# Attention plus a mixture of experts on one core: gate and up projections with the weights stationary

## The edit

In the expert stage the gate and up weights become the stationary operand, so that the products come out with the hidden units on the partitions and the transpose hT falls away. As stationary weights they are read from one of four slots (`w_slot`), into which ScalarE copies the 128 x 512 weights of each block, at an address from a register. The hand-overs from TensorE to ScalarE and VectorE get four buffers (eight for `h_t` and, instead of 16, for `yb`). The routing weight is applied in ScalarE's copy of the result and no longer in VectorE's product; VectorE's `wh` and ScalarE's `hidden` copy go. In one turn TensorE does xT of n+2, gu of n and y of n-4; ScalarE does the result of n-5, the tanh of n and the weights of n+2. The loop has 16 rounds of 16 blocks.

```diff
-        yb_all = sb("yb_all", [P, 16, D])
+        NYB = 8
+        yb_all = sb("yb_all", [P, NYB, D])
...
+        NH_T = 8
+        h_t = [sb(f"h_t{i}", [P, P]) for i in range(NH_T)]
+        yb = [yb_all[:, i, :] for i in range(NYB)]
+        w_slot = [sb(f"w_slot{i}", [P, KC, 2 * HE]) for i in range(4)]
...
+        ps_gu = [ps_g[2], ps_av, ps_u[0][:, 0, :], ps_u[0][:, 1, :]]
...
-        BODY = 2 * NR
+        BODY = NR
...
+            def tanh(n, k):
                 act.wait_ge(gu_ps, n + 1)
+                if not (isinstance(n, int) and n < 4):
+                    act.wait_ge(gate_sb, n - 3)
+                nc.scalar.activation(tnh[k % 4][:], ps_gu[k % 4][:, 0:HE], ACT.Tanh, scale=0.5).then_inc(tanh_sb, 1)
+
+            def fetch(n, k, e):
+                if not (isinstance(n, int) and n < 4):
+                    act.wait_ge(gu_ps, n - 3)
+                nc.scalar.activation(w_slot[k % 4][:, :, :], w_gu[:, bass.ds(e, 1), :, :].rearrange("p o c n -> p (o c) n"),
+                                     ACT.Copy).then_inc(w_set, 1)
+
+            def result(n, k):
                 act.wait_ge(y_ps, n + 1)
...
+                nc.scalar.activation(yb[k % NYB][:], ps_y[k % 2][:, 0:D], ACT.Copy, scale=ent[k][:, 1:2].bitcast(F32)
+                                     ).then_inc(y_sb, 1)
+
+            def iterations(n0, count):
...
+                e = {0: expert_of(n0 + 2)} if ahead else {}
+                for k in range(count):
+                    n = n0 + k
+                    if not (isinstance(n, int) and n < 5):
+                        result(n - 5, (k - 5) % NR)
+                    tanh(n, k % NR)
+                    if k in ahead:
+                        fetch(n + 2, (k + 2) % NR, e[k])
+                    if k + 1 in ahead:
+                        e[k + 1] = expert_of(n + 3)
...
-                for c in range(KC):
-                    ins = nc.tensor.matmul(ps_gu[s][:, 0:2 * HE], x_t[s][:, c * P:(c + 1) * P],
-                                           w_gu[:, bass.ds(e, 1), c, :], start=(c == 0), stop=(c == KC - 1))
+                pe.wait_ge(w_set, n + 1)
+                if not (isinstance(n, int) and n < 4):
+                    pe.wait_ge(h_sb, n - 3)
+                for u in range(2):
+                    for c in range(KC):
+                        ins = nc.tensor.matmul(ps_gu[s][:, u * P:(u + 1) * P], w_slot[s][:, c, u * HE:(u + 1) * HE],
+                                               x_t[s][:, c * P:(c + 1) * P],
+                                               start=(u == 0 and c == 0), stop=(c == KC - 1), skip_group_check=True)
                 ins.then_inc(gu_ps, 1)
 
-            def hT(n, k, first):
-                s = k % 2
...
-                nc.tensor.transpose(ps_h[s][:, 0:P], hw[s][:], ident[:]).then_inc(ht_ps, 1)
...
+                    if not (isinstance(n, int) and n + 2 >= NBLOCK):
+                        xT(n + 2, (k + 2) % NR)
+                    e = None
+                    if not (isinstance(n, int) and n < 4):
+                        e = expert_of(n - 4)
+                    gu(n, k % NR)
+                    if e is not None:
+                        y(n - 4, (k - 4) % NR, e)
...
-                nc.vector.tensor_scalar(wh[s][:], ent[k][:, 1:2].bitcast(F32), 0.5, None, ALU.mult)
...
+                nc.vector.scalar_tensor_tensor(out=h_t[k % NH_T][:], in0=gt[s][:], scalar=0.5,
+                                               in1=ps_gu[k % 4][:, HE:2 * HE], op0=ALU.mult, op1=ALU.mult
                                                ).then_inc(h_sb, 1)
```

More of the change, by code:

```diff
@@ L1112, in phase_bc @@
         ent = [xg[i][:, D:ROW].bitcast(I32) for i in range(NR)]
-        x_t = [sb(f"x_t{i}", [P, D]) for i in range(2)]
-        tnh = [sb(f"tnh{i}", [P, HE]) for i in range(2)]
+        x_t = [sb(f"x_t{i}", [P, D]) for i in range(4)]
+        tnh = [sb(f"tnh{i}", [P, HE]) for i in range(4)]
         gt = [sb(f"gt{i}", [P, HE]) for i in range(2)]
[L1116 to L1121, removed]
+        NH_T = 8
+        h_t = [sb(f"h_t{i}", [P, P]) for i in range(NH_T)]
+        yb = [yb_all[:, i, :] for i in range(NYB)]
+        w_slot = [sb(f"w_slot{i}", [P, KC, 2 * HE]) for i in range(4)]
+        w_set = sem("w_set")
+        ps_x = [ps_g[0], ps_g[1]]
+        ps_gu = [ps_g[2], ps_av, ps_u[0][:, 0, :], ps_u[0][:, 1, :]]
         ps_y = [ps_u[1][:, i, :] for i in range(2)]
@@ L1128, in phase_bc @@
         y_out = [sem(f"y_out{i}") for i in range(NR)]
-        xt_ps, gu_ps, ht_ps, y_ps = sem("xt_ps"), sem("gu_ps"), sem("ht_ps"), sem("y_ps")
-        xt_sb, tanh_sb, gate_sb, h_sb, ht_sb, y_sb = [sem(n) for n in
-                                                      ("xt_sb", "tanh_sb", "gate_sb", "h_sb", "ht_sb", "y_sb")]
+        xt_ps, gu_ps, y_ps = sem("xt_ps"), sem("gu_ps"), sem("y_ps")
+        xt_sb, tanh_sb, gate_sb, h_sb, y_sb = [sem(n) for n in ("xt_sb", "tanh_sb", "gate_sb", "h_sb", "y_sb")]
         block = stack.enter_context(nc.Block())
-        BODY = 2 * NR
+        BODY = NR
         LOOPS = (NBLOCK - 2 * NR) // BODY
@@ L1143, in expert_loop @@
                     stage(i * BODY + NR + k, k % NR, False)
-                    if once and k == NR:
+                    if once and k == NR // 2:
                         once(i)
@@ L1178, in _, with expert_of @@
         def _(act):
-            def tanh(n, k, first):
-                s = k % 2
+            def expert_of(n):
+                return act.value_load(expert[0:1, bass.ds(n, 1)], min_val=0, max_val=E - 1)
+            def tanh(n, k):
                 act.wait_ge(gu_ps, n + 1)
[L1182 to L1191, removed]
@@ L1193, in result @@
-            def result(n, k, first):
-                s = k % 2
-                act.wait_ge(y_ps, n + 1)
[L1196 to L1215, removed]
-            with act.Fori(0, LOOPS) as i:
-                for k in range(BODY):
-                    iteration(i * BODY + 2 * NR + k, k % NR, False)
-            hidden(NBLOCK - 1, NR - 1, False)
@@ L1220, in _ @@
-            result(NBLOCK - 2, NR - 2, False)
-            result(NBLOCK - 1, NR - 1, False)
+                if not (isinstance(n, int) and n < 4):
[6 more added lines that the diff above has]
+                                     ACT.Copy).then_inc(w_set, 1)
@@ new lines, in result @@
+            def result(n, k):
+                act.wait_ge(y_ps, n + 1)
+                if not (isinstance(n, int) and n < NYB):
+                    kb = (k - NYB) % NR
+                    act.wait_ge(y_out[kb], (n - NYB - kb) * (16 // NR) + 16)
+                nc.scalar.activation(yb[k % NYB][:], ps_y[k % 2][:, 0:D], ACT.Copy, scale=ent[k][:, 1:2].bitcast(F32)
+                                     ).then_inc(y_sb, 1)
+            def iterations(n0, count):
+                last = n0 + count == NBLOCK if isinstance(n0, int) else False
+                ahead = [k for k in range(count) if not (last and k + 2 >= count)]
+                e = {0: expert_of(n0 + 2)} if ahead else {}
[8 more added lines that the diff above has]
+                        e[k + 1] = expert_of(n + 3)
@@ L1223, in _ @@
+            act.wait_ge(ready, 1)
+            for n in range(2):
+                fetch(n, n, expert_of(n))
+            iterations(0, NR)
+            with act.Fori(0, LOOPS) as i:
+                iterations(i * BODY + NR, BODY)
+            iterations(NBLOCK - NR, NR)
+            for n in range(NBLOCK - 5, NBLOCK):
+                result(n, n % NR)
         @block.gpsimd
@@ L1237, in scatter @@
                 pool.indirect_dma_start(y_dram[:, :], bass.IndirectOffsetOnAxis(ap=ent[k][:, 0:1], axis=0),
-                                        yb[k][:, :], None, bounds_check=TOKENS * TOPK - 1, oob_is_err=False
+                                        yb[k % NYB][:, :], None, bounds_check=TOKENS * TOPK - 1, oob_is_err=False
                                         ).then_inc(y_out[k], 16)
@@ L1256, in _, with xT @@
             pe.wait_ge(ready, 1)
-            def xT(n, k, first):
+            def xT(n, k):
                 s = k % 2
                 pe.wait_ge(block_in[k], (n - k) * (16 // NR) + 16)
-                if not (first and k < 2):
+                if not (isinstance(n, int) and n < 2):
                     pe.wait_ge(xt_sb, n - 1)
@@ L1268, in expert_of, with gu @@
                 return pe.value_load(expert[0:1, bass.ds(n, 1)], min_val=0, max_val=E - 1)
-            def gu(n, k, first, e):
-                s = k % 2
+            def gu(n, k):
+                s = k % 4
                 pe.wait_ge(xt_sb, n + 1)
-                for c in range(KC):
-                    ins = nc.tensor.matmul(ps_gu[s][:, 0:2 * HE], x_t[s][:, c * P:(c + 1) * P],
-                                           w_gu[:, bass.ds(e, 1), c, :], start=(c == 0), stop=(c == KC - 1))
+                pe.wait_ge(w_set, n + 1)
[6 more added lines that the diff above has]
```

(58 more changed lines are left out.)

## What the kernel has to compute

```python
def _L0_ffn_ref(x, router_w, router_bias, gate_w, up_w, down_w, sgate_w, sup_w, sdown_w):
    TOPK = 4
    flat = x.reshape(B * T, D)                               # 8192 x 256
    scores = softmax(flat @ router_w.T + router_bias)        # 32 experts
    topk_scores, topk_idx = jax.lax.top_k(scores, TOPK)
    topk_scores = topk_scores / jnp.clip(topk_scores.sum(-1, keepdims=True), 1e-12, None)
    h = silu(einsum('nd,ehd->neh', flat, gate_w)) * einsum('nd,ehd->neh', flat, up_w)   # hidden width 128
    expert_out = einsum('neh,edh->ned', h, down_w)
    sel = jnp.take_along_axis(expert_out, topk_idx[:, :, None], axis=1)
    out = (sel * topk_scores[:, :, None]).sum(axis=1)
    out = out + silu(flat @ sgate_w.T) * (flat @ sup_w.T) @ sdown_w.T
    return out.reshape(B, T, D)

xn = _layernorm(x)
x = x + attention(xn, Wq, Wk, Wv, Wo) + _L0_ffn_ref(xn, ...)
```

## Baseline

| what | us |
|---|---|
| time, median of 3 runs (2217.1 to 2221.19) | 2217.26 |
| time of the profiled execution | 2226.45 |
| span of its profile | 2224.6 |
| first tanh of the expert stage starts at | 1589.98 |
| last scatter of the expert stage starts at | 2089.71 |
| TensorE busy / ScalarE busy / VectorE busy, from 2000 to 2080 | 78.29 / 39.27 / 48.66 |
| granted TensorE clock, from 2000 to 2080 | 1.00 |

### Its profile

How to read it: one execution, slowest core, us unless ns; L and a number is a source line. 1 busy time by engine, 2 the same in 40 slices (tenths; PEclk the granted TensorE clock), 3 DMA queues, 4 the chain that set the end, 5 groups by cost and what they waited for, 6 DMA issues and landing times. The chain is left out here.

```text
span 2224.6 us, 40408 instructions
## 1 busy us (share of the span) xinstructions
PE 1860.1 (84%) x10417; PEld 1117.3 (50%) x10418; DVE 1387.9 (62%) x3462; ACT 803.2 (36%) x1667; POOL 705.8 (32%) x704
## 2 busy tenths in 40 slices
PE   5898998988989889998888988879699999999500
PEld 2354554445445444454444544444478878878400
DVE  5666667665676666767666676643466656656487
ACT  2334334343333334333343333423144444444200
POOL 5312314132131321313223142220255555555300
PEclk8999999998999899999999999886799999999755
DMA  6151542606235062450614516168555555555399
GB/s 137 48 108 28 114 52 72 105 20 123 38 86 97 27 119 33 97 93 31 119 29 100 83 42 114 22 130 212 156 170 170 170 161 170 168 155 171 99 352 330
DMA packets 171114, 253.03 MB, mean 114 GB/s; under 512 B 24757, under 2 KB 120894, under 8 KB 171072
## 3 DMA queue, kind: packets, MB, share of 16 engines
q1 hardware_dynamic: 123136, 164.14, 35.4%
q0 software_dynamic: 26112, 67.42, 8.5%
q10 hardware_dynamic: 21824, 20.98, 3.1%
HBM read 112.54 MB, written 92.70 MB: 92 GB/s over the span
## 5 line engine op out<-in xcount | busy, mean ns | idle before, releaser
L723 DVE TENSOR_REDUCE neg<-ps_u 128x2 f32<-128x768 f32 (+3 forms) x384 | 392.8, 1043 | 254.9 <-PE ps_u L974 159.7
L508 POOL DMA_INDIRECT values<-we_gu,slot x256 | 248.4, 970 | 754.6 <-ACT we_gu L580 542.7
L1237 POOL DMA_INDIRECT y_dram<-yb_all,xg x288 | 283.0, 983 | 235.5 <-issue 167.9
L1001 PE MATMUL ps_u<-q_st,k_st 50*128 50x512 f32 (+3 forms) x1024 | 172.5, 397 | 98.6 <-DVE neg L723 41.6
L954 PE MATMUL ps_g<-we_gu 128*128 128x512 f32 x512 | 250.2, 621 | 0.5
L970 PE MATMUL ps_u<-k_st,q_st 48*128 48x128 f32 (+3 forms) x1024 | 189.2, 407 | 49.2 <-DVE neg L723 24.3
L600 ACT ACTIVATE we_d<-ps_u 128x1024 f32<-128x1024 f32 x160 | 161.2, 1021 | 173.3 <-PE ps_u L1012 159.0
L600 ACT ACTIVATE probs<-ps_u 128x1024 f32<-128x1024 f32 x160 | 159.1, 1021 | 157.1 <-PE ps_u L1012 156.7
L970 PEld LDWEIGHTS ps_u<-k_st,q_st 48*128 48x128 f32 x1024 | 89.6, 192 | 190.7 <-issue 95.5
L1001 PEld LDWEIGHTS ps_u<-q_st,k_st 50*128 50x128 f32 x1024 | 89.7, 203 | 181.2 <-DVE neg L723 61.1
L1289 PE MATMUL ps_u<-we_d,h_t 128*128 x576 | 174.2, 384 | 0.0
(11 more groups left out here) (171 smaller groups left out, 2945.0 us busy)
## 6 DMA issues: line engine op xcount, KB each, us to landing
xg<-values SPq DMA_DIRECT2D x288, 129.0 KB
ys<-y_dram SPq DMA_DIRECT2D x64, 512.0 KB, 5.3
q_st<-we_gu SPq DMA_DIRECT2D x192, 128.0 KB, 4.3
k_st<-we_gu SPq DMA_DIRECT2D x192, 128.0 KB, 6.8
we_gu<-x SPq DMA_DIRECT2D x16, 512.0 KB
xres<-x SPq DMA_DIRECT2D x16, 512.0 KB
sum_dram<-osum SPq DMA_DIRECT2D x16, 512.0 KB
we_gu<-wgu_e ACTq DMA_DIRECT2D x16, 512.0 KB, 5.7
```

Of the source, the lines that this page charges most:

```text
L508: pool.indirect_dma_start(values[:, :], bass.IndirectOffsetOnAxis(ap=slot[:, k:k + 1], axis=0), xs[:, t % 2, j, :], None).then_inc(scatter ...
L723: nc.vector.tensor_reduce(neg[:, g % 2, i, :, k0:k0 + nk], ps[:, :, 0:nk * n].rearrange("p a (k n) -> p a k n", n=n), AX.X, ALU.max, negat ...
L1001: nc.tensor.matmul(ps[:, a, lo:lo + n], k_st[rows, h, kt * P:(kt + 1) * P], q_st[rows, h, kt * P:SEQ], start=(lo == 0), stop=False, skip_g ...
L1237: pool.indirect_dma_start(y_dram[:, :], bass.IndirectOffsetOnAxis(ap=ent[k][:, 0:1], axis=0), yb[k][:, :], None, bounds_check=TOKENS * TOP ...
```

## Timing with the edit

The edit cost 2.4% of the run time.

| what | before | after |
|---|---|---|
| time, median of 10 runs each (us) | 2217.18 (2211.24 to 2228.46) | 2274.09 (2259.56 to 2281.12) |
| ratio, with its 95% interval | | 1.0245 [1.022, 1.0271] |
| first tanh of the expert stage (us) | 1589.98 | 1581.79 |
| last scatter of the expert stage (us) | 2089.71 | 2134.77 |
| between the two (us) | 499.73 | 552.98 |

The stage is 53 us longer in the profiled executions, and the medians are 57 us apart: the loss lies in the expert stage. The mean block there takes 1.90 us instead of 1.72 (250 blocks in its middle).

What follows compares the result with a forecast made beforehand. TensorE was taken to bound the expert stage: 27 us saved over 288 blocks, with seams about cancelling (29 us against 27), takes 2217 us to 2192 us. The range was 2166 to 2220 us, with chance 0.76 of faster.

Steps and rivals of the forecast that it cites:

- Turns back to back on TensorE, 1.63 us a block before: Expert stage before: TensorE's matmuls start back to back inside a round, 1.63 us a block, 469 us for 288 blocks.
- The transpose falls away, eight short pairs take as long as four long ones, 1.53 to 1.54 us a block: TensorE, expert stage: hT's 0.11 us goes, gu stays as long, each pair costs a few ns; 1.53 to 1.54 us a block.
- The strongest rival: TensorE's gu: eight short pairs paced by 0.19 us weight loads, gu 1.52 us, about 2378 us; no separate chance, slower overall 0.15.
- 288 x 0.093 = 27 us saved: Expert stage on TensorE: 0.093 us less for each of 288 blocks, 27 us saved.
- ScalarE keeps the pace with the copy, if reading the expert's number costs little: ScalarE, expert stage: idle 0.70 us a block, loses the hidden copy, gets a 0.59 us weight copy, should keep pace.
- The reservation: ScalarE, expert stage: it keeps the pace only if reading the expert's number holds it up little; no size given.
- A seam costs 3 us before, as one row showed: Between loop rounds before: one row shows 2.45 us waiting for VectorE's copy, then gu at 2.07 us; 3 us a seam.
- Seams at 1.7 us, 17 for 9, so they cancel: Between loop rounds: 17 seams at 1.7 us instead of 9 at 3 us, 29 us against 27, about cancelling.
- The milder rival: Between loop rounds: seams stay at 3 us, 24 us more, which leaves 2214 us; no separate chance given.
- Four buffers cover a late ScalarE or VectorE: At the seams: four buffers should cover a late VectorE or ScalarE, so a seam is put at 1.7 us instead of 3.

## Review

### Why the forecast of a faster kernel was wrong

**Main cause.** The change was forecast to take 2217 us down to 2192, since it takes the transpose of the hidden values (0.11 us a block) off TensorE, which bounds the expert stage. It took 2274 us, 1.0245 times the time before [1.022, 1.0271]. The shorter turn was reached, and the loss comes with it: where TensorE takes about 1.52 to 1.55 us for a turn (its work for one block) instead of 1.63, its semaphore updates arrive late every few blocks, by 0.2 to 4.8 us in the kernel after (1.4 us in the median), and everything behind them waits. The run that bears it out left the transpose out of the old kernel and kept the rest of the old dataflow (weights moving, two buffers, no weight copies). Its undisturbed turn fell to 1.52 us, and the kernel became slower, 2254.77 against 2219.51 us (1.0156 [1.0132, 1.018]), with 90 late stretches (groups of updates over 0.15 us late) in 250 blocks, 102 us in all, where the kernel before has 14 with 19 us. The kernel after has 165 with 173 us. A turn that saves 0.085 us is paid with blocks of 2 us and more: 85 of 250 instead of 25.

**How it is read.** In the kernel after, TensorE starts a gate-and-up product at 1592.90 us and is through with it at 1593.96. It goes on in order with the next transposes at 1594.23 and the next product at 1594.45. But ScalarE's tanh of that product starts only at 1595.11, after 1.50 us with nothing to do, because the update of the semaphore came at 1595.086 and not at 1593.975. In the turn before, the tanh followed the end by 0.03 us. ScalarE's and VectorE's own updates stay on time (0.01 us).

**Point by point.**
- *Turns back to back on TensorE, 1.63 us a block before.* Right inside a round.
- *The transpose falls away, eight short pairs take as long as four long ones, 1.53 to 1.54 us a block.* Right for an undisturbed turn: 1.545 us, with 1.06 instead of 1.03 us for the gate-and-up product. The strongest rival, short pairs paced by a weight load of 0.19 us, which would have given 2378 us, did not come: eight pairs in 1.06 us, of which the last matmul itself is 0.28, leave 0.11 us from pair to pair. The Trainium skill ("TensorE: Matmul & The Clock Gate", Back-to-back issue gap) says that in a stream of such pairs load and matmul are pipelined, and gives about 81 ns a pair at 128 columns. The trace agrees that they are pipelined; its float32 pairs stand 112 ns apart, and the measurement decides.
- *288 x 0.093 = 27 us saved.* This step failed. It took the undisturbed turn for every turn outside the seams (the joints between two loop rounds) and put late updates at nothing. The mean block went from 1.724 to 1.905 us, and 288 x 0.18 = 52 us were lost.
- *ScalarE keeps the pace with the copy, if reading the expert's number costs little.* Right for the copy: 629 ns, and in the old kernel a copy of that size added to each block left the time as it was (0.9995 [0.998, 1.001]). The reservation mattered: with the copy always of one expert, so that ScalarE reads no number, the new kernel is at 1.0158 [1.0126, 1.0191] instead of 1.0245. Some 0.9 of the 2.45% go with those reads, though that run also copied the same weights each time, which may have a share. Most of the late stretches stay, 159 where the new kernel has 165.
- *A seam costs 3 us before, as one row showed: a gate-and-up product with 2.45 us of waiting, at 1968.24 us.* Misread, and this is where the forecast could have been saved. That row is the twelfth block behind the nearest loop branch ahead of it (1944.71 us). It is one of the old kernel's 14 late stretches: a product through at 1965.03 us, its tanh at 1968.50. That the product behind the wait takes 2.07 instead of 1.03 us goes with the granted clock: 0.52 from 1968 to 1970 us, so at the lower level (1.2 GHz) for most of that time, after TensorE had waited 2.45 us. A true seam there costs 2.1 us, with every recorded update on time. So the kind of wait that ate the gain already stood in the row that was read, under another name. But every kernel that was run has such a wait at this block (217 to 224 of 288) and at one other (119 to 123), so the row alone did not show that shorter turns would bring many.
- *Seams at 1.7 us, 17 for 9, so they cancel.* Not where the loss is: only 13 of the 85 long blocks stand among the first three turns of a round. With rounds of 32 blocks, and so the old number of seams, the new kernel is at 1.0234 [1.021, 1.0258], but that longer loop also brought code loads (60 packets instead of 22), so by itself it is no clean test. The milder rival, seams that stay at 3 us, would have given 2214 us and is far from the 2274 too.
- *Four buffers cover a late ScalarE or VectorE.* This step failed too. The change was described with four buffers for all that TensorE hands over, but only the gate-and-up product has them; the PSUM buffers of the transposed rows and of the result are still two each. And it was TensorE's own word that came late, by up to 4.8 us and thus three turns, and the next late stretch follows a few blocks on. With turns as short as before (the down product of block n-2 instead of n-4) the loss was larger, 1.0301 [1.0279, 1.0322], so the depth does help.

**What else was tried.** Gate and up as two wide matmuls in the new kernel brought nothing back (1.0248 [1.0215, 1.0281]). The same product as four narrow ones in the old kernel, at 1.655 us a turn, cost 0.84% and left 3 late stretches. So it is neither the shape of the matmuls nor the mere number of instructions: the slow one of the two records 53 a block, the other 63.

**What stays open.** Why the updates come late. Two things go with them. TensorE's late updates are let go mostly 42 to 43 ns apart. The Trainium skill ("TensorE: Matmul & The Clock Gate", The cost: per-tile semaphore tail) says that TensorE's increments are written one after the other and gives 26.3 ns for each. Here too they come one after the other, the step is longer, and a queue of two or three such steps is far from a microsecond. And SyncE is often held then: its register instructions, mostly under 0.16 us, take 0.69 to 0.72 us each at 1598.45, 1599.225 and 1600.696. Of the 95 that take 0.4 us or more in 250 blocks after, 75 touch a time in which an update is late, which is 47% of the time; the kernel before has 29, and only 6 of them do. Something shared by the engines' signals would fit, but no run here isolates it: a rate of recorded events by itself does not order the kernels, since the one with narrow matmuls has more than the slow one with wide ones. Eight additional increments a block on ScalarE and VectorE made the old kernel slower as well (1.023 [1.0189, 1.027]) with turns of 1.63 us, but they say little of signals: the longer loops brought 98 packets of code loads instead of 24, and pauses of 2.6 to 3.8 us behind the loop branches of these two engines. Code loads are not behind the late updates of the change: between 1680 and 2050 us there are none in the kernels before and after and in the old one without the transpose. The Trainium skill ("NOTIFIC — the notification-queue block", Interfaces) names a block that takes in the engines' records and can stall an engine when its inner queue fills; no run here shows whether it takes part. All these times come from executions that were recorded, so whether recording has a share in them can't be read from them. The old kernel without the transpose also has one TensorE signal a block fewer and a ScalarE copy that reads SBUF; that the pace of the turn and not one of these brings the late updates is argued and not shown. It is the simplest reading of that run together with the new kernel's variants, all at 1.51 to 1.55 us and all with 94 or more late stretches. The direct test, the new kernel slowed to 1.63 us a turn, was not run.

### What to carry to other kernels

A saving on the bounding engine is a saving only if what it hands over arrives as before: beside its busy rows, compare the end of each product with the start of its consumer, turn by turn. Place a long turn by the loop's branches before calling it a seam. If the best turn has the forecast length and the mean turn has not, look for updates that come late, and test the saving alone by leaving the operation out of the old kernel; it can show in one run whether faster turns pay at all. Before a control run is read, compare its instruction packets with those of the kernel it is held against: two runs here lengthened a loop and with it loaded code again in its rounds. Reading a number from a table on an engine that was idle half the time may not be free either: the run without it was 0.9% of the time faster.

### What the runs showed of the hardware that was not expected

- TensorE's semaphore updates can arrive 0.2 to 4.8 us after the modelled end of the product while TensorE itself goes on and ScalarE's and VectorE's recorded updates are on time; some of SyncE's register instructions take about 0.7 us each in such stretches.
- A kernel can become slower by taking an operation of 0.11 us off the engine that bounds it: 1.0156 with the transpose left out and ScalarE copying the untransposed values.
- Eight float32 pairs of 128 moving columns take 1.06 us, four of 256 take 1.03: the weight loads of 0.19 us are hidden at 0.11 us from pair to pair.
- Four instructions more a block in the loops of ScalarE and of VectorE brought 98 packets of kind instruction instead of 24 and pauses of 2.6 to 3.8 us behind their loop branches.
